# Aligned attention and mixture of experts on eight cores: one walk step merged into placement, another order of the weight squares, and two output sums given to ScalarE and GpSimd

## The diff under test

In the walk, the fourth step within the groups (row 0) is dropped: its result is the entry of the next group, and a fifth pattern in `place_row` places that. The first mask's comparison reads PSUM and stands before the copy of the spans. The sums of squares of w2 move behind the low halves of w1 on ScalarE and TensorE, and TensorE's preparatory steps move to later pairs of rows. In the feed-forward GpSimd makes the bfloat16 parts of the gates and the square root before its first low half, `hidden` runs one slot further ahead, the bias matmuls open the sums of slot 4, and of slot 7 (`AIDED`) the first two sums are made by a scaling on ScalarE and an addition on GpSimd.

```diff
--- before.py
+++ after.py
@@ -131,7 +131,7 @@
         gather = sb("gather", [P, 2, QB, 2 * P - LANES], F16)
         spread = sb("spread", [P, 2, NG, P], F16)
         owner = sb("owner", [P, 2, NG])
-        place_row = sb("place_row", [P, GROUP, P], F16)
+        place_row = sb("place_row", [P, GROUP + 1, P], F16)
         batch = sb("batch", [P, B])
 
         st = sb("st", [P, B, 6])
@@ -172,7 +172,7 @@
         U = sb("U", [P, NG + 1])
         own_u = sb("own_u", [P, NG, LANES], F16)
         V = sb("V", [P, GROUP + 1])
-        VB = sb("VB", [P, GROUP + 1, B], F16)
+        VB = sb("VB", [P, GROUP, B], F16)
         junk = sb("junk", [P, S])
         span = sb("span", [P, 2, B])
         below = d2
@@ -199,6 +199,8 @@
         usum = sb("usum", [P, B, E])
         uerr = sb("uerr", [P, B, E])
         res = sb("res", [P, B, E])
+        res2 = sb("res2", [P, B, E])
+        aided = sb("aided", [P, 2, DM])
         cf = sb("cf", [P, B, NB], BF16)
         cfb = cf[:, :, 0:6 * E].rearrange("p k (b e) -> p k b e", e=E)
         cfT = sb("cfT", [NB, TOK], BF16)
@@ -246,7 +248,7 @@
             "low_r", "mask_r", "al", "x1_r", "st2_r", "mv2_r", "ve2", "rs2"))
         lg_ps, lg_r, spa, above_r, chain, sort_r, pw, rt, cfT_ps, cfT_r = (sem(n) for n in (
             "lg_ps", "lg_r", "spa", "above_r", "chain", "sort_r", "pw", "rt", "cfT_ps", "cfT_r"))
-        h_ps, h_r, hs_r, hi2_r, hl_r, y_r, acc_r, o_out = (sem(n) for n in ("h_ps", "h_r", "hs_r", "hi2_r", "hl_r", "y_r", "acc_r", "o_out"))
+        scaled_r, added_r, parts_r, h_ps, h_r, hs_r, hi2_r, hl_r, y_r, acc_r, o_out = (sem(n) for n in ("scaled_r", "added_r", "parts_r", "h_ps", "h_r", "hs_r", "hi2_r", "hl_r", "y_r", "acc_r", "o_out"))
 
         block = ctx.enter_context(nc.Block())
 
@@ -293,6 +295,7 @@
         RING = (7, 0, 6)
         pY = [[bank[RING[(2 * s + k // 2) % 3]][:, DM * (k % 2):DM * (k % 2) + DM] for k in range(B)] for s in range(NE)]
         SHARED = 4
+        AIDED = NE - 2
         expert = [E if s == SHARED else s - (s > SHARED) for s in range(NE)]
 
         def send(eng, b):
@@ -341,11 +344,11 @@
                 sync.dma_start(bias[6 * E + part:6 * E + part + 1, :], b2part[E:NE, part, :]).then_inc(b_in, 16)
 
             for k in range(0, B, 2):
-                sync.wait_ge(acc_r, B * (NE - 1) + k + 1)
+                sync.wait_ge(acc_r, B * (NE - 1) - 2 + k + 1)
                 sync.dma_start(o_v[:, k, :], xt[:, k, :]).then_inc(o_out, 16)
             sync.wait_ge(o_out, 16 * B)
         READY = 7
-        SELECT = 6
+        SELECT = 7
         LANE = 14
         B_LOADS = 9
 
@@ -464,7 +467,6 @@
 
             pool.wait_ge(code_r, 2)
             low(jumps[:, 2:GROUP, 1:S], code[:, 2:GROUP, 1:S], code[:, 2:GROUP, 0:S - 1]).then_inc(jumps_r, 1)
-            jump(0)
 
 
             for k, part in enumerate(HALVES):
@@ -482,12 +484,28 @@
                 pool.wait_ge(hs_r, s + 1)
                 low(halves[:, s % 3, 1, :], hsc[:, s % HSC, :], halves[:, s % 3, 0, :]).then_inc(hl_r, 1)
 
-            low_halves(0)
             pool.wait_ge(sort_r, B)
             nc.gpsimd.tensor_tensor(root[:, :, :], sorted_sp[:, :, 0:2].rearrange("p k a -> p a k"), half[:, 0:2 * B].rearrange("p (a k) -> p a k", a=2),
                                     ALU.pow).then_inc(pw, 1)
-            for s in range(1, NE):
+            low_halves(0)
+            pool.wait_ge(rt, 2)
+            low_halves(1)
+            low_halves(2)
+            nc.gpsimd.tensor_copy(cfb[:, :, 2:5, :], gate[:, :, :].unsqueeze(2).to_broadcast([P, B, 3, E])).then_inc(parts_r, 1)
+            pool.wait_ge(parts_r, 1)
+            nc.gpsimd.tensor_tensor(res[:, :, :], gate[:, :, :], cfb[:, :, 2, :], ALU.subtract).then_inc(parts_r, 1)
+            pool.wait_ge(parts_r, 2)
+            nc.gpsimd.tensor_copy(cfb[:, :, 1:6:4, :], res[:, :, :].unsqueeze(2).to_broadcast([P, B, 2, E])).then_inc(parts_r, 1)
+            pool.wait_ge(parts_r, 3)
+            nc.gpsimd.tensor_tensor(res2[:, :, :], res[:, :, :], cfb[:, :, 1, :], ALU.subtract).then_inc(parts_r, 1)
+            pool.wait_ge(parts_r, 4)
+            nc.gpsimd.tensor_copy(cfb[:, :, 0, :], res2[:, :, :]).then_inc(parts_r, 1)
+            for s in range(3, NE):
                 low_halves(s)
+            for k in range(2):
+                pool.wait_ge(scaled_r, k + 1)
+                pool.wait_ge(acc_r, B * (AIDED - 1) + k + 1)
+                nc.gpsimd.tensor_tensor(xt[:, k, :], xt[:, k, :], aided[:, k, :], ALU.add).then_inc(added_r, 1)
 
         @block.scalar
         def _(act):
@@ -663,13 +681,13 @@
             first_weights_high()
             turned_weights()
             spreads(0)
+            for n in range(KT * (NE // TRIO)):
+                first_weights_low(n)
             for k in range(2):
                 second_squares(k)
             small_squares()
             all_squares()
             spreads(1)
-            for n in range(KT * (NE // TRIO)):
-                first_weights_low(n)
             identities()
             means()
             for h in range(2):
@@ -739,8 +757,12 @@
 
                     act.wait_ge(cfT_ps, 1)
                     nc.scalar.copy(cfT[:, :], pC).then_inc(cfT_r, 1)
+            act.wait_ge(y_r, B * AIDED + 2)
+            act.wait_ge(rt, 2)
+            for k in range(2):
+                nc.scalar.mul(aided[:, k, :], pY[AIDED][k], gout[:, k, expert[AIDED]:expert[AIDED] + 1]).then_inc(scaled_r, 1)
             for k in range(1, B, 2):
-                act.wait_ge(acc_r, B * (NE - 1) + k + 1)
+                act.wait_ge(acc_r, B * (NE - 1) - 2 + k + 1)
                 act.dma_start(o_v[:, k, :], xt[:, k, :]).then_inc(o_out, 16)
 
         @block.tensor
@@ -841,7 +863,7 @@
             mm.then_inc(psum0_r, 1)
 
             def other_squares():
-                pe.wait_ge(d2_r, 1)
+                pe.wait_ge(w1l_r, KT * (NE // TRIO))
                 pe.wait_ge(wsum_r, 5)
                 for k in range(2):
                     mm = nc.tensor.matmul(pSum, ones[:, :], wpart[:, k, 1:4], start=(k == 0), stop=(k == 1))
@@ -855,7 +877,7 @@
                 i, trio = n // (NE // TRIO), n % (NE // TRIO)
                 pe.wait_ge(idw_r, 1)
                 pe.wait_ge(rwF_r, 2)
-                pe.wait_ge(wsum_r, 6)
+                pe.wait_ge(d2_r, 1)
                 pe.wait_ge(sel_r, SELECT)
                 if i:
                     pe.wait_ge(w1l_r, trio + 1)
@@ -907,16 +929,16 @@
                     turn_weights()
                 if n in (4, 5):
                     stretched_tokens(n - 4)
-                if n == 7:
-                    other_squares()
                 if 8 <= n < 8 + KT * (NE // TRIO):
                     first_weights(n - 8)
-                if n in (16, 17):
-                    context_scaled(n - 16)
-                if n in (18, 19):
-                    context_rest(n - 18)
-                if n in (21, 22):
-                    centred_copy(n - 21)
+                if n == 20:
+                    other_squares()
+                if n in (22, 23):
+                    context_scaled(n - 22)
+                if n in (25, 26):
+                    context_rest(n - 25)
+                if n in (28, 29):
+                    centred_copy(n - 28)
 
 
             pe.wait_ge(centl_r, 2)
@@ -947,10 +969,13 @@
             pe.wait_ge(v_r, 1)
             raise_clock(3, bank[5][:, 128:256])
             pe.wait_ge(vb_r, 1)
-            for r in range(GROUP):
-                mm = nc.tensor.matmul(pSpan, place_row[:, r, :], VB[:, r:r + 2, :], start=(r == 0), stop=(r == GROUP - 1))
-            mm.then_inc(span_ps, 1)
-            raise_clock(4, bank[5][:, 128:256])
+            for r in range(1, GROUP):
+                nc.tensor.matmul(pSpan, place_row[:, r, :], VB[:, r - 1:r + 1, :], start=(r == 1), stop=False, skip_group_check=True)
+            nc.tensor.matmul(pSpan[:, B:2 * B], place_row[:, 0, :], VB[:, 0, :], start=False, stop=False, skip_group_check=True)
+
+            nc.tensor.matmul(pSpan[:, 0:B], place_row[:, GROUP, :], VB[:, GROUP - 1, :], start=False, stop=True,
+                             skip_group_check=True).then_inc(span_ps, 1)
+            raise_clock(3, bank[5][:, 128:256])
 
             pe.wait_ge(span_r, 1)
             pe.wait_ge(tok_ps, KT)
@@ -1013,6 +1038,7 @@
             hidden(2)
             hidden(3)
             hidden(4)
+            hidden(HOLD)
             pe.wait_ge(w2l_r, 2)
 
             def second(s):
@@ -1030,28 +1056,31 @@
                             pe.wait_ge(rB_r, 1)
                         elif n == 2:
                             pe.wait_ge(lg_r, 1)
+                        elif n == 2 * AIDED + 3:
+                            pe.wait_ge(scaled_r, 2)
                         else:
                             pe.wait_ge(acc_r, 2 * (n - 3) + 2)
+                        if s == SHARED:
+                            for j in (k, k + 1):
```

(58 more changed lines are left out.)

## The program it belongs to

```python
# per sequence: dynamic time warping of ctx against layernorm(x), 128 x 128
D = sqrt(max(|a|^2 + |b|^2 - 2 a.b, 0))
R[i, j] = D[i, j] + min(R[i-1, j], R[i, j-1], R[i-1, j-1])
...
# walk back from (127, 127); every ctx row i is added to the column j that its step visits
expanded = zeros((128, 256)).at[j_idx].add(ctx[i_idx] * valid)
x = x + tanh(g_xattn) * expanded
# feed-forward on X = layernorm(x): one shared expert, 8 routed ones of which 2 are combined
act = sqrt(softplus(X @ routing_W.T + expert_bias))
combine = one_hot(top_2(act)) * act
h_e = silu(X @ W1_e + b1_e);  y_e = h_e @ W2_e + b2_e
x = x + tanh(g_ffn) * (y_shared + sum_e combine_e * y_e)
```

## The kernel as it stood

| | before |
|---|---|
| time, median of 3 runs (range) | 111.06 us (109.98 to 111.37) |
| profiled execution, its own time | 111.51 us |
| its span, slowest core (all cores) | 109.7 us (107.8 to 109.7) |
| busy VectorE | 93.6 us (85%) |
| busy TensorE | 80.5 us (73%) |
| busy ScalarE | 64.0 us (58%) |
| busy GpSimd | 41.6 us (38%) |
| chain that ended last | VectorE 49%, TensorE 27%, issue 7%, DMA 6%, GpSimd 6% |

### One profiled run, no edit

How to read it: one execution, slowest core, us unless ns; L and a number is a source line. 1 busy time by engine, 2 the same in 40 slices (tenths; PEclk the granted TensorE clock), 3 DMA queues, 4 the chain that set the end, 5 groups by cost and what they waited for, 6 DMA issues and landing times.

```text
span 109.7 us, 2203 instructions; the slowest of 8 cores (107.8 to 109.7 us)
## 1 busy us (share of the span) xinstructions
PE 80.5 (73%) x582; PEld 58.4 (53%) x582; DVE 93.6 (85%) x566; ACT 64.0 (58%) x124; POOL 41.6 (38%) x84
## 2 busy tenths in 40 slices
PE   3889933279039997769355997698998795999940
PEld 3768823078026564437254996673745363647720
DVE  5488764999999999999999888757699999978990
ACT  0847658695677336799990000308598992996300
POOL 7568649700009700003400992003009744252700
PEclk9999985557995999999999599759999999999996
DMA  2969415658000000000000000000000000000015
GB/s 59 266 156 313 84 31 77 35 115 306 16 6 0 0 0 3 0 0 6 0 6 6 1 0 6 0 0 0 6 0 0 0 3 0 0 0 0 0 59 139
DMA packets 9280, 4.66 MB, mean 42 GB/s; under 512 B 4154, under 2 KB 9220, under 8 KB 9268
## 3 DMA queue, kind: packets, MB, share of 16 engines
q1 hardware_dynamic: 7716, 3.53, 13.8%
q10 hardware_dynamic: 1392, 0.85, 2.9%
q0 software_dynamic: 160, 0.14, 0.9%
HBM read 3.70 MB, written 0.79 MB: 41 GB/s over the span
## 4 chain that ended last, share of the span: by engine, by line
DVE 49%; PE 27%; issue 7%; DMA 6%; POOL 6%; DVEq 1%; ACT 1%; POOLq 0%
PE bank L984 10%; DVE arena L1171 9%; DVE arena L1184 8%; PE bank L1036 8%; DVE arena L1181 5%; DVE DF L1153 4%; DVE LF L1158 4%; DVE xt L1387 4%; DMA Dall<-lane_rows 3%; DMA xt<-x 3%; DVE junk L1253 3%; POOL rstd L372 2%; PE bank L930 2%; PE bank L931 1%; DVE junk L1266 1%
## 5 line engine op out<-in xcount | busy, mean ns | idle before, releaser
L1181 DVE TENSOR_TENSOR_SCAN arena<-arena,Dall 128x33 f32<-128x33 f32 x70 | 15.4, 220 | 2.4 <-DMA Dall<-lane_rows 2.2
L412 POOL TENSOR_TENSOR Dall<-turned,Dall 128x512 f16<-128x512 f32 x9 | 10.4, 1159 | 15.4 <-ACT turned L725 15.4
L1036 PE MATMUL bank<-w,Dall 128*128 128x256 f16 x108 | 14.0, 273 | 2.7 <-DVE xt L1387 2.1
L752 PE MATMUL bank<-ident,ones 128*128 128x128 f32 x68 | 11.6, 313 | 3.5 <-POOL ones L360 1.8
L1171 DVE TENSOR_TENSOR arena<-arena 128x32 f32<-128x32 f32 x70 | 13.8, 198 | 0.0
L1036 PEld LDWEIGHTS bank<-w,Dall 128*128 128x128 f16 x108 | 9.6, 98 | 6.9 <-DVE xt L1387 2.8
L1387 DVE SCALAR_TENSOR_TENSOR xt<-bank,gout,xt 128x256 f32<-128x256 f32 x32 | 13.0, 475 | 0.1
L879 PE MATMUL bank<-DF,gather 128*128 128x128 f16 x64 | 9.9, 229 | 4.2 <-DVE LF L1158 4.2
L984 PE MATMUL bank<-xT,w 128*128 128x512 f16 x54 | 12.7, 380 | 0.3 <-ACT xT L520 0.3
L752 PEld LDWEIGHTS bank<-ident,ones 128*128 128x128 f32 x68 | 10.3, 220 | 4.0 <-POOL ones L360 1.8
L879 PEld LDWEIGHTS bank<-DF,gather 128*128 128x128 f16 x64 | 6.6, 103 | 7.2 <-DVE DF L1153 4.7
(11 more groups left out here) (263 smaller groups left out, 203.8 us busy)
## 6 DMA issues: line engine op xcount, KB each, us to landing
w1f<-L_ffn_rW SPq DMA_DIRECT2D x2, 512.0 KB, 6.9
w2f<-L_ffn_rW SPq DMA_DIRECT2D x1, 1024.0 KB, 7.3
xt<-x SPq DMA_DIRECT2D x4, 128.0 KB, 3.7
ct<-ctx ACTq DMA_DIRECT2D x4, 128.0 KB, 4.1
out<-xt SPq DMA_DIRECT2D x2, 128.0 KB, 2.5
out<-xt ACTq DMA_DIRECT2D x2, 128.0 KB, 2.5
lane_rows<-dist SPq DMA_DIRECT2D x3, 64.0 KB, 1.8
w1f<-L_ffn_sW SPq DMA_DIRECT2D x1, 128.0 KB, 5.0
```

What stands on the lines that cost most here:

```text
L412: return nc.gpsimd.tensor_tensor(o, whole, high, ALU.subtract)
L752: nc.tensor.matmul(o, ones[:, :], ident[:, :], start=True, stop=True)
L1036: mm = nc.tensor.matmul(pY[s][k], halves[:, s % 3, a, S * k:S * k + S], w2[:, b, expert[s], :], start=(k % 2 == 0 and (a, b) == (0, 0)), s ...
L1181: nc.vector.tensor_tensor_scan(R[:, t + 1, :], M[:, t, :], Dall[:, t, :], BIG, ALU.min, ALU.add).then_inc(costs, 1)
```

## On the chip

New time over old: 0.9679, so faster.

The changed kernel took 107.21 us (median of 10 runs, 106.92 to 108.11) against 111.15 us for the kernel before (median of 10 runs, 109.98 to 111.93). The ratio is 0.9679, with a 95% interval of 0.9636 to 0.9721. The ratio is taken from the executions in which neither die fell behind at a lower clock, so it gives 3.6 us where the two medians differ by 3.9 us.

The account below looks back on a forecast made before the run. VectorE was taken to bound the kernel where the change acts. In the feed-forward 1.9, 0.8 and 0.7 us made 3.4 us; less 0.3 us handover, plus 0.5 us walk, 3.6 us: 111.06 to 107.4 us, range 105.8 to 109.1 us.

Parts of the forecast that it names:

- The walk: In the walk, one of four dependent steps goes, about 0.5 us off; comparing from PSUM ahead of the copy may add 0.1 us.
- The order of the squares: Reordered squares of w2 should neither give nor cost; the last scale was estimated to come between 44 and 47 us.
- the feared delay: In the strongest way to a slower kernel, scales come after 47.6 us and hold up the recurrence by some 2 us.
- the recurrence runs at its own pace throughout: The cost recurrence was said to keep its own pace of 0.5 us a step throughout.
- The gate parts: In the feed-forward, the gate parts leave VectorE, freeing the 1.9 us between a normalisation's end and the next sums.
- The hidden sums further ahead: At the shared slot, VectorE's 0.6 and 0.4 us waits for TensorE shrink; about 0.7 us was expected back.
- Two sums given away: In the feed-forward, two sums of 0.41 us each leave VectorE, 0.8 us.
- the handover: GpSimd's two additions of 256 columns were put at some 0.6 us each; 0.3 us was taken off the gain.

## Looking back

### Why the prediction came out right, and where its sum was wrong

The prediction was 107.4 us, within 105.8 to 109.1 us; measured were 107.21 us, ratio 0.9679 (0.9636 to 0.9721). The total held, but only partly for the reasons given: one term was right, three were mis-sized, and three were missing, of which two added and one took away. That the sum came so close is luck.

The main cause of the gain is that VectorE, which paces the feed-forward, loses less time there: fewer of its instructions start while GpSimd works (0.87 us on one cast and 0.50 us on one product), and it waits less for TensorE. The work that was taken off it gave the smaller part, 0.86 us of 3.61 us. The feed-forward went from 32.34 us (first hidden matmul to last output sum, median of the cores) to 28.73 us at full granted clock. Going back to the old kernel piece by piece gives its parts. With only the reorderings left of the feed-forward's change (GpSimd's order, two normalisations behind the gates, the bias matmuls first in the shared slot) it took 30.69 us (1.65 us less). With the hidden sums one slot further ahead it was 29.59 us (a further 1.10 us). With the gate parts on GpSimd it was 28.97 us (0.62 us), and with two sums of slot 7 given away 28.73 us (0.24 us). With the feed-forward put back whole and the rest of the change kept, it took 32.33 us again and the kernel 109.83 us beside 111.61 us for the kernel before.

- **The walk (right).** The dropped step and the comparison from PSUM were put at 0.5 us and 0.1 us. The stretch from `own_u` to the first mask went from 3.89 us to 3.32 us, 0.57 us.
- **The order of the squares (wrong: put at zero, it gave 0.33 to 0.42 us).** The scale came at 45.7 us, inside the estimated 44 to 47 us and in time for its use at 47.6 us, so the feared delay did not happen. The step that failed is that the recurrence runs at its own pace throughout. It went from 36.94 us to 36.52 us, and with the old order put back into the changed kernel it took 36.88 us instead of 36.55 us. GpSimd subtracts the parts of the bias twice, 0.66 us each as a rule, and a VectorE instruction that starts within one ends with it and takes up to 0.7 us instead of 0.2 us. All such instructions of the recurrence together lose 0.75 us in the kernel before and 0.44 us in the changed one (against their usual length, medians of the cores). With the new order ScalarE delivers what GpSimd subtracts about 2 us later, and the second subtraction falls behind the recurrence.
- **The gate parts (mis-sized: put at 1.9 us, worth 0.62 us as a move).** The gap is there (1.83 us by its rows), but it was not all VectorE's work. One cast in them took 1.10 us because it started inside a GpSimd subtraction of 1.16 us; put back on VectorE in the changed kernel, where GpSimd is idle at that time, the five instructions took 1.0 us, and the stage 29.33 us instead of 28.73 us. The rest of the 1.0 us went mostly into a wait: with the parts gone, VectorE stands 0.31 us at slot 3 for TensorE's products.
- **The reorderings (missing: 1.65 us, the largest single term).** The prediction gave nothing to GpSimd's new order, to the two normalisations moved behind the gates, or to the bias matmuls standing first. In the timelines (core 0) of the kernel before and of the one with the reorderings alone, the cast among the gate parts takes 0.21 us instead of 1.08 us, 0.87 us less: VectorE comes to it 0.46 us earlier in the stage and GpSimd to its subtraction 0.22 us later, so that they no longer meet. The stretch before the first output sum is 0.45 us shorter (12.44 us to 11.99 us). There the multiplication by the root gives 0.50 us, but another product still starts within GpSimd's first low half and takes 1.03 us instead of 0.19 us. VectorE's three waits around the shared slot are 0.31 us shorter (0.15, 0.56 and 0.42 us against 0.15, 0.46 and 0.21 us). Together that is 1.63 us. This is read from the two timelines; no run takes the reorderings apart.
- **The hidden sums further ahead (mechanism right, size off).** TensorE's pauses behind unfinished sums did cost VectorE waits. Put at 0.7 us, it was 1.10 us without the other reliefs and 1.05 us with them. Without the other reliefs three waits of 0.15, 0.46 and 0.21 us went, 0.82 us of the 1.10 us.
- **Two sums given away (mis-sized).** Put at 0.8 us less 0.3 us for the handover, they gave 0.24 us: VectorE then waits 0.35 us for TensorE's last products, and its last six sums take 2.53 us instead of 2.44 us. GpSimd's additions took 0.73 us each, not some 0.6 us. VectorE no longer bounds the end alone.
- **TensorE's clock (missing, took 1.1 us away).** In the first profile of the changed kernel the granted clock was 0.81, between its levels of 1.2 and 2.4 GHz, on all cores from 88 to 92 us and on cores 4 to 7 up to 100 us. TensorE had been busy for all 4 us of every such window since 76 us. The stage took 29.84 us there (29.6 us on cores 0 to 3, 30.2 us on cores 4 to 7, medians) and 28.73 us in another profile of the same kernel at 1.00. The Trainium skill, "TensorE: Matmul & The Clock Gate", section "Seeing it yourself", tells of a peak-current limit that takes a whole die to 13/16, or 81.2%, once three of its cores run dense matmuls, and holds it there while the load lasts. The level agrees with the trace. That it lasts as long as the load the trace does not bear out: on core 0 the clock was back at 0.98 from 92 to 96 us, with TensorE busy in all 4 us, as on the other cores of its die. Nor did it come each time: in the other profile of the same kernel TensorE was busy for all 4 us of every window from 76 to 88 us as well, and the clock stayed at 1.00.

The stages at full clock make 0.42, 0.57 and 3.61 us, 4.60 us. Less 1.11 us for the clock that is 3.5 us, and the ratio of 0.9679 on 111.15 us makes 3.6 us (the plain medians, 3.9 us). The predicted sum of 3.6 us was close because the missing 1.65 and 0.42 us, with 0.4 us more from the hidden sums, nearly made up for the gate parts, put 1.3 us too high, the two sums, 0.3 us too high, and the clock.

What decides whether the granted clock falls to 0.81 stays open: eight later profiles, of the changed kernel and of seven kernels with parts of it put back, had 1.00 from 84 to 100 us on all cores. At full clock the changed kernel took 105.89 us beside 112.07 us for the kernel before, below the 107.4 us that were predicted.

### What to carry to other kernels

When an instruction of a few dozen columns takes several times its usual length, look at what GpSimd does at that moment before counting it as work that can be moved. Shifting GpSimd's instruction, or the start of VectorE's, may give the same for nothing: here 0.87 us of the 1.8 us of gate parts went away without moving them, and 0.84 us of the same kind are still there in the changed kernel, on a product beside the first low half. Where two engines feed each other through a ring of buffers, take the parts of a change back one by one and then together, since here three parts worth 0.24, 0.60 and 1.05 us each by themselves stood on a fourth of 1.65 us that nobody had priced.

### What the runs showed of the hardware

A VectorE instruction whose operands lie in SBUF was held until a GpSimd instruction already under way ended. This was seen for products of two SBUF tiles (0.67 us for 0.18 us, 1.03 us for 0.19 us), a scan (0.69 us for 0.22 us), a comparison (0.70 us for 0.22 us) and a cast (1.10 us for 0.21 us), and each ended within 0.2 us of GpSimd's instruction. The output sums, with one input from PSUM, kept to 1.65 us for four beside the same subtractions. The Trainium skill, "SBUF — State Buffer", section "Who interferes with whom", says that a VectorE instruction with two SBUF inputs, or a cast in its two-port mode, shares a port pair with GpSimd, and that whichever is second waits for the whole instruction of the other. The traces agree that both kinds are held; in which mode the cast ran they do not show.

TensorE at a granted clock of 0.81 made 26 to 28 matmuls in 4 us where it made 30 to 33 at 1.00, and a stage of 28.7 us took 1.1 us longer (median of the cores): 0.8 to 0.9 us where the low clock lasted some 6 us, 1.3 to 1.5 us where it lasted some 15 us.
